# A two-layer transformer block on eight cores: the first norm subtracts only the mean ahead of the turn, and small VectorE blocks change places

## What was changed

The first norm of each sequence (`ln1`) subtracts only the mean before the turn (`centred`). What it leaves out is brought in later: V is multiplied by the inverse deviation of its token as it is copied out of PSUM, and the mean squares of Q and K get EPS * (var + EPS) of their token in place of EPS. In the prologue the norm of the gate vector `u`, its scaling, its turn and its columns move behind the first one to two chunks of K. In the iterations the ALiBi columns, the comparison of experts, the routing weights, `al`, `wT`, `gate 8`, `up 8`, and the rounding of `sel` change places; three of the V copies of the first iteration go from VectorE to ScalarE; a table load stands at the head of slot 4 of the second iteration. The order of the loads from HBM stays.

```diff
-    [("tq", 4), ("tk", 4), ("ty", 1), ("v1", 1), ("al", 1), ("v1", 2), ("v1", 3)],
+    [("tq", 4), ("tk", 4), ("ty", 1), ("v1", 1), ("v1", 2), ("v1", 3), ("al", 1)],
...
-    [("tq", 0), ("tk", 0), ("ty", 5), ("ty", 6), ("v0", 1), ("al", 0), ("v0", 2), ("v0", 3)],
+    [("tq", 0), ("tk", 0), ("ty", 5), ("ty", 6), ("v0", 1), ("v0", 2), ("v0", 3), ("al", 0)],
...
-    [("tq", 7), ("tk", 7), ("ty", 4), ("gate", 6), ("up", 6), ("wT", 0), ("gate", 7), ("up", 7), ("gate", 8), ("up", 8)],
-    [("ty", 5), ("ty", 6), ("wbc", 0), ("wbc", 1), ("wbc", 2)],
+    [("tq", 7), ("tk", 7), ("ty", 4), ("gate", 6), ("up", 6), ("gate", 7), ("up", 7)],
+    [("ty", 5), ("gate", 8), ("up", 8), ("ty", 6), ("wT", 0), ("wbc", 0), ("wbc", 1), ("wbc", 2)],
...
+def v_on_scalar(t, kind, i):
+    return t != 0 or kind == "v1" and i > 0
...
             ln_rsqrt("ln1", -1, 1)
-            pool.wait_ge(u_var, 1)
-            pool.tensor_tensor(u_norm[:, 2:3], u_norm[:, 1:2], neg_half[0:H, 0:1], ALU.pow).then_inc(u_rnorm, 1)
...
             pool.memset(al[:, :, :], 0.0).then_inc(pads_ready, 1)
+            pool.wait_ge(u_var, 1)
+            pool.tensor_tensor(u_norm[:, 2:3], u_norm[:, 1:2], neg_half[0:H, 0:1], ALU.pow).then_inc(u_rnorm, 1)
...
-                if kind in ("v0", "v1") and t != 0:
+                if kind in ("v0", "v1") and v_on_scalar(t, kind, i):
...
-                                   ACT.Copy).then_inc(v_ready, 1)
+                                   ACT.Copy, scale=v_scale[t + off][:, i:i + 1]).then_inc(v_ready, 1)
...
                 for m in range(PAIRS):
+                    if t == 0 and m == 7:
+                        sel_rounded()
+                    if t == 1 and m == 4:
+                        act.preload_act_table_set("exp_and_others")
...
-                    if t == 0 and m == GU_SLOT:
-                        sel_rounded()
...
                 elif kind == "xT":
-                    if t >= 0:
-                        pe.wait_ge(ln_out["ln1"], nth(t, off, 1, 0))
                     for n in range(NT):
-                        if t == -1:
-                            pe.wait_ge(first_normed, n + 1)
+                        pe.wait_ge(centred_tile, nth(t, off, NT, n))
                         last = pe.transpose(w[:, n * P:(n + 1) * P], normed[:, n, :], ident[:, :])
...
-                    if (kind, i) == ("xT", 0):
+                    if (kind, i) == ("qk0", 1):
                         turn_u()
...
+            def centred(t, off):
+                dve.wait_ge(ln_aggr["ln1"], nth(t, off, NT, NT - 1))
+                for i in range(NT):
+                    dve.tensor_scalar(normed[:, i, :], xin[:, i, :], ln_mv["ln1"][:, i, 0:1], None,
+                                      ALU.subtract).then_inc(centred_tile, 1)
+
+            def eps_of_rows(t, off):
+                dve.tensor_scalar(eps_rows[:, :, 0], ln_mv["ln1"][:, :, 1], EPS, EPS, ALU.add, ALU.mult).then_inc(eps_ready, 1)
...
             ln_statistics("ln1", rows(xin), -1, 1)
-            dve.wait_ge(u_in, 32)
-            ...
-            dve.memset(u_cols[:, :], 0.0)
-            dve.wait_ge(ln_rstd["ln1"], 1)
-            for n in range(NT):
-                dve.tensor_scalar(normed[:, n, :], xin[:, n, :], ln_mv["ln1"][:, n, 0:1], ln_rs["ln1"][:, n:n + 1],
-                                  ALU.subtract, ALU.mult).then_inc(first_normed, 1)
-            dve.sem_inc(ln_out["ln1"], 1)
+            centred(-1, 1)
+            eps_of_rows(-1, 1)
             split_w("k", 0)
...
-                dve.tensor_scalar(msq[:, :, :], ssq[:, is_q, :, :], 1.0 / D, EPS, ALU.mult, ALU.add).then_inc(msq_ready, 1)
+                dve.scalar_tensor_tensor(out=msq[:, :, :], in0=ssq[:, is_q, :, :], scalar=1.0 / D,
+                                         in1=eps_rows[:, :, :].to_broadcast([P, NT, HG]), op0=ALU.mult,
+                                         op1=ALU.add).then_inc(msq_ready, 1)
...
             def prologue():
-                unit_u()
...
                     if (kind, i) == ("xT", 0):
                         split_w("q", 0)
+                        norm_of_u()
+                    if (kind, i) == ("qk0", 0):
+                        unit_u()
+                    if (kind, i) == ("qk0", 1):
+                        u_columns()
+                    if (kind, i) == ("qk0", 2):
                         query_scale()
-                        u_columns()
-                    if (kind, i) == ("qk0", 1):
                         omega_slopes()
...
             def iteration(t):
...
-                    if t == 1 and m == 6:
-                        route_weights(t, -1, chain)
...
                         if kind == "tk":
...
+                            if t == 0 and m == 3:
+                                alibi_columns(t, 0, 1)
+                            if t == 0 and m == 7:
+                                alibi_columns(t, 1, 0)
+                            if t == 1 and m == 6:
+                                route_compare(t, -1, chain)
+                                route_experts(t, -1, chain)
...
+                    if t == 1 and m == 6:
+                        route_weights(t, -1, chain)
...
-                    if t == 0 and m == 2:
-                        alibi_columns(t, 0, 1)
-                    if t == 0 and m == 6:
-                        alibi_columns(t, 1, 0)
                     if t == 0 and m == 3:
-                        ln_apply("ln1", normed, rows(xin), t, 1)
+                        centred(t, 1)
+                        eps_of_rows(t, 1)
...
-                    if t == 1 and m == 5:
-                        route_compare(t, -1, chain)
-                        route_experts(t, -1, chain)
```

More of the change, by code:

```diff
@@ L249, in build @@
         ln_rs = {n: sb(f"{n}_rstd", [P, NT]) for n in ln_st}
+        v_scale = [ln_rs["ln1"], sb("v_scale1", [P, NT])]
+        eps_rows = sb("eps_rows", [P, NT, 1])
         soft = r_ga[:, :, :, :].rearrange("p n g k -> p n (g k)")
@@ L316, in build @@
         proj_copied = sem("proj_copied")
-        first_normed = sem("first_normed")
+        centred_tile = sem("centred_tile")
         wqk_ready = sem("wqk_ready")
@@ L333, in build @@
         ln_out = {n: sem(f"{n}_applied") for n in ln_st}
+        eps_ready = sem("eps_rows_ready")
         xT_turned = sem("xT_turned")
@@ L558, in ln_rsqrt @@
                 pool.wait_ge(ln_eps[name], nth(t, off, 1, 0))
-                pool.tensor_tensor(ln_rs[name][:, :], ln_ve[name][:, :], neg_half[:, 0:NT],
-                                   ALU.pow).then_inc(ln_rstd[name], 1)
+                root = v_scale[t + off] if name == "ln1" else ln_rs[name]
+                pool.tensor_tensor(root[:, :], ln_ve[name][:, :], neg_half[:, 0:NT], ALU.pow).then_inc(ln_rstd[name], 1)
             ln_rsqrt("ln1", -1, 1)
-            pool.wait_ge(u_var, 1)
-            pool.tensor_tensor(u_norm[:, 2:3], u_norm[:, 1:2], neg_half[0:H, 0:1], ALU.pow).then_inc(u_rnorm, 1)
             for g in range(2):
@@ L781, in piece @@
                                    ACT.Copy).then_inc(proj_copied, 1)
-                if kind in ("v0", "v1") and t != 0:
+                if kind in ("v0", "v1") and v_on_scalar(t, kind, i):
                     g = int(kind[1])
                     act.wait_ge(v_proj, nth(t, off, N_V, g * NT + i))
+                    act.wait_ge(ln_rstd["ln1"], nth(t, off, 1, 0))
                     if i == 0 and not first_head(t, off):
                         act.wait_ge(y_ready, nth(t, off, H, HG * (g + 1) - 1 - H))
+                    if (t, kind, i) == (0, "v1", 1) or (t, kind, i) == (1, "v1", 0):
+                        act.wait_ge(v_ready, nth(t, off, N_V, g * NT + i - 1))
                     act.activation(vg[g][:, i, 0:HG * VW].rearrange("p (h d) -> p h d", d=VW)[:, :, 0:D],
                                    bank(t, kind, i)[:, :].rearrange("p (h d) -> p h d", d=D),
-                                   ACT.Copy).then_inc(v_ready, 1)
+                                   ACT.Copy, scale=v_scale[t + off][:, i:i + 1]).then_inc(v_ready, 1)
                 if kind == "xT":
@@ L1301, in _ @@
             ln_statistics("ln1", rows(xin), -1, 1)
-            dve.wait_ge(u_in, 32)
-            step(dve.tensor_tensor(u_sq[:, :], u_heads[:, :], u_heads[:, :], ALU.mult))
-            step(dve.tensor_reduce(u_norm[:, 0:1], u_sq[:, :], AX_X, ALU.add))
-            dve.tensor_scalar(u_norm[:, 1:2], u_norm[:, 0:1], NORM_FLOOR ** 2, None, ALU.max).then_inc(u_var, 1)
-            dve.memset(u_cols[:, :], 0.0)
-            dve.wait_ge(ln_rstd["ln1"], 1)
-            for n in range(NT):
-                dve.tensor_scalar(normed[:, n, :], xin[:, n, :], ln_mv["ln1"][:, n, 0:1], ln_rs["ln1"][:, n:n + 1],
-                                  ALU.subtract, ALU.mult).then_inc(first_normed, 1)
-            dve.sem_inc(ln_out["ln1"], 1)
+            centred(-1, 1)
+            eps_of_rows(-1, 1)
             split_w("k", 0)
@@ L1319, in query_scale, with norm_of_u @@
```

(21 more changed lines are left out.)

## The computation

```
def _layernorm(x, axis=-1, eps=1e-05):
    m = jnp.mean(x, axis=axis, keepdims=True)
    v = jnp.var(x, axis=axis, keepdims=True)
    return (x - m) / jnp.sqrt(v + eps)
...
def _rmsnorm(x, w):
    var = jnp.mean(jnp.square(x), axis=-1, keepdims=True)
    return x * jax.lax.rsqrt(var + EPS_RMS) * w
...
# attention: x (16, 512, 128), H = 16 heads of D = 64, EPS_RMS = 1e-05
q, k, v = ((x @ W).reshape(B, T, H, D) for W in (Wq, Wk, Wv))
q = _rmsnorm(q, q_rms_w)
k = _rmsnorm(k, k_rms_w)
omega_eff = jax.nn.softplus(omega) * slopes
u_n = u / jnp.maximum(jnp.linalg.norm(u, axis=-1, keepdims=True), U_L2_EPS)
gate = jax.nn.softplus(jnp.einsum('bthd,hd->bht', k, u_n) / math.sqrt(D))
bias = -dist[None, None] * omega_eff[None, :, None, None] * gate[:, :, None, :]
scores = jnp.einsum('bihd,bjhd->bhij', q, k) * scale + bias      # causal
y = jnp.einsum('bhij,bjhd->bihd', softmax(scores), v).reshape(B, T, H * D)
return y @ Wproj
...
# experts: 16 of width 64 in 4 groups, 2 groups and then 4 experts kept by rank, and a shared one of 128
h = jax.nn.silu(x @ gate_w.T) * (x @ up_w.T)
...
x = x + _layernorm(attention(_layernorm(x)))
x = x + _layernorm(experts(_layernorm(x)))
```

## The kernel as it stood

| | before |
|---|---|
| median of three runs | 253.86 us |
| lowest and highest | 253.08, 277.93 us |
| the profiled execution | 254.71 us |
| span of its slowest core (core 7) | 253.0 us |
| spans of the other cores | 250.4 to 252.0 us |
| mean granted clock, by core | 0.974 to 0.989 |

### Its profile

How to read it: one execution, slowest core, us unless ns; L and a number is a source line. 1 busy time by engine, 2 the same in 40 slices (tenths; PEclk the granted TensorE clock), 3 DMA queues, 4 the chain that set the end, 5 groups by cost and what they waited for, 6 DMA issues and landing times.

```text
span 253.0 us, 6675 instructions; the slowest of 8 cores (250.4 to 253.0 us)
## 1 busy us (share of the span) xinstructions
PE 228.7 (90%) x2675; PEld 188.9 (75%) x2675; DVE 176.8 (70%) x494; ACT 142.5 (56%) x309; POOL 58.4 (23%) x114
## 2 busy tenths in 40 slices
PE   0497999996999999799999999899989999999892
PEld 0385677975788787677898788678767888998691
DVE  2669698777667758758726895688985468577943
ACT  3398888682668878349736756935454221425120
POOL 1550763210121320203021322303020213100142
PEclk9999999996799999799999999999999999999997
DMA  4698001000000000000000000000000000000011
GB/s 119 226 300 235 3 0 44 3 3 0 1 3 3 4 1 3 0 3 3 3 0 3 1 3 3 1 3 3 0 3 3 1 3 0 3 0 0 4 41 41
DMA packets 5550, 6.76 MB, mean 27 GB/s; under 512 B 1200, under 2 KB 3632, under 8 KB 5520
## 3 DMA queue, kind: packets, MB, share of 16 engines
q1 hardware_dynamic: 5168, 6.06, 8.3%
q10 hardware_dynamic: 352, 0.28, 0.3%
HBM read 5.82 MB, written 0.52 MB: 25 GB/s over the span
## 4 chain that ended last, share of the span: by engine, by line
PE 69%; DVE 17%; ACT 5%; issue 4%; POOL 2%; DMA 1%; POOLq 0%; DVEq 0%; ACTq 0%
PE ps_scores L958 13%; PE ps_work L989 13%; PE ps_work L932 6%; PE ps_work L933 5%; PE ps_work L934 5%; PE ps_work L939 5%; PE ps_scores L966 3%; PE ps_work L1130 3%; PE ps_work L997 3%; PE ps_work L1070 3%; PE ps_work L1195 2%; PE ps_scores L1139 2%; DMA xin<-in_x 1%; ACT sq L762 1%; DVE th L1583 1%
## 5 line engine op out<-in xcount | busy, mean ns | idle before, releaser
L700 ACT ACTIVATE probs<-ps_scores 128x384 f32<-128x384 f32 (+1 forms) x96 | 43.6, 533 | 27.3 <-PE ps_scores L966 27.2
L587 POOL TENSOR_SCALAR_AFFINE_SELECT probs<-probs 128x384 f32<-128x384 f32 x64 | 30.3, 506 | 115.2 <-ACT probs L700 115.2
L989 PE MATMUL ps_work<-v,probs 128*64 128x66 f32 x1280 | 40.9, 223 | 0.0
L989 PEld LDWEIGHTS ps_work<-v,probs 128*64 128x64 f32 x1280 | 38.7, 138 | 2.8 <-issue 2.7
L958 PE MATMUL ps_scores<-q_lo,k_hi 64*128 64x256 f32 (+2 forms) x128 | 29.1, 449 | 0.1
L1405 DVE TENSOR_REDUCE ssq<-sq 128x8 f32<-128x512 f32 x32 | 21.4, 681 | 9.8 <-ACT sq L762 9.3
L1418 DVE TENSOR_TENSOR qk<-qk,rms 128x512 f32<-128x512 f32 x32 | 23.7, 778 | 0.1
L932 PE MATMUL ps_work<-w_lo,xT_hi 128*128 128x512 f32 x48 | 22.7, 472 | 1.0 <-ACT xT_hi L793 1.0
L958 PE MATMUL ps_scores<-q_hi,k_hi 64*128 64x256 f32 (+2 forms) x128 | 21.3, 327 | 0.0
L958 PE MATMUL ps_scores<-q_hi,k_lo 64*128 64x256 f32 (+2 forms) x128 | 21.2, 327 | 0.0
L762 ACT ACTIVATE sq<-ps_work 128x512 f32<-128x512 f32 x32 | 19.6, 613 | 2.8 <-PE ps_work L934 1.3
(11 more groups left out here) (212 smaller groups left out, 462.8 us busy)
## 6 DMA issues: line engine op xcount, KB each, us to landing
hT<-in_gate_up_T SPq DMA_DIRECT2D x3, 256.0 KB, 7.3
dn<-in_down_T SPq DMA_DIRECT2D x1, 576.0 KB, 9.6
xin<-in_x SPq DMA_DIRECT2D x2, 256.0 KB, 3.7
hT<-in_Wk SPq DMA_DIRECT2D x2, 256.0 KB, 5.9
hT<-in_Wq SPq DMA_DIRECT2D x2, 256.0 KB, 7.5
probs<-in_WkT SPq DMA_DIRECT2D x1, 512.0 KB, 7.3
hT<-in_Wv SPq DMA_DIRECT2D x2, 256.0 KB, 7.6
wp<-in_Wproj SPq DMA_DIRECT2D x1, 512.0 KB, 9.9
```

The lines of the kernel that those rows point to most:

```text
L587: last = pool.affine_select(out=v, in_=v, compare_op=ALU.is_ge, fill=0.0, base=0, pattern=[[0, len(cols)], [1, P]], channel_multiplier=-1)
L700: act.activation(pr[2 * (m % 2) + b][:, c0:c0 + n], ps_s[(3 * m + k) % 2][b][:, skipped:skipped + n], ACT.Exp).then_inc(exp_ready, 1)
L989: last = pe.matmul(y[rows_, i * P:i * P + VW], pr[h % 4][:, at:at + P // 2], vg[g][:, j, c:c + VW], start=(j == 0), stop=(j == i))
```

## Expected

Away from its ends the kernel was taken to be bound by TensorE, its waits and the low clock behind them. Start, first batch and second batch: 253.9 - 1.2 - 6.5 - 0.8 = 245.4 us, range 242.0 to 250.5.

## On the chip

The kernel now needs 0.53% more time.

| | before | after |
|---|---|---|
| median of 20 runs, us | 253.85 | 255.94 |
| lowest | 252.72 | 252.74 |
| ratio, with its 95% interval | 1 | 1.0053 (1.0030 to 1.0076) |
| profiled execution, us | 254.71 | 255.95 |
| span of its slowest core | 253.0 | 254.2 |

A forecast was written before the change was run, and what follows sets the result against it.

The forecast's parts named there:

- The start loses the two GpSimd steps, 1.2 us.: First norm's chain at the start: two GpSimd steps, 0.20 and 1.03 us, leave it; nearly 1.5 us with handovers, 1.2 counted.
- a late weight could only eat up part of the gain: At the start, late constants or weights may take part of nearly 1.5 us, so 1.2 us was counted.
- The columns no longer stand ahead of the heads, so 6.5 of 8.3 us are gained.: First batch, ALiBi columns behind the next pair's turns: waits 1.96 + 1.67 and low clock 3.0 + 1.7 us, 6.5 counted.
- 3.0 + 1.7 us of low clock.: First batch, TensorE behind the two y_pair waits: granted clock 0.50 for 6 us and 0.66 for 5 us loses this.
- 0.8 us in the second batch.: Second batch: expert comparison moved, routing weights behind SiLU products, table load ahead of exponentials; 0.8 us, without its own row.
- The forecast of the whole.: Whole kernel: from 253.9 to 245.4 us, range 242.0 to 250.5; faster by over 2%: 0.80.
- The way to the slower side: Columns leave new low-clock waits; selection-table rounding and table load each open a bubble: 259.5 us; over 2% slower: 0.03.

## Review

### Why the prediction was wrong

The main cause of the measured outcome: the change put a wait among the first chunks of matrix products, and on some of the eight cores TensorE worked at half its pace for 10 us and more afterwards. Before, TensorE turned the gate vector ahead of its first chunk. In the changed kernel it turns it between the second and the third, and VectorE handles the vector only behind the low part of Wq, a load that was rounded at 8.0 us on one core and at 10.25 us on another. TensorE waited for it there on every core, 0.3 to 2.5 us. On three of eight cores the products then ran 0.43 us apart, not 0.23, until 23 to 29 us, where all were done with that pace at 14 to 16 us before, and these three began their scores at 30.9 to 32.9 us, where all began at 26.7 to 28.9 us before. The slowest of the eight sets the time. With the vector's norm and scaling alone moved ahead of Wq, the ratio to the kernel before fell from 1.0053 to 0.9985. With five products that nothing reads in front of the vector's turn, which keep TensorE busy there, all cores began at 26.6 to 27.8 us and the ratio was 1.0004.

The late weight is only one part of the wait. On the two cores with the longest waits, 1.5 and 2.5 us, about 1 us was VectorE's scaling of the vector, which took 1.3 us instead of 0.3. Nor does the length of the wait say which core turns slow: one of the three late cores had waited 0.3 us, as long as cores that began on time. Two of the three (first scores at 30.9 and 32.1 us) stayed at the slow pace of the start until 23 and 24 us; the third (32.9 us) had left it, and its granted clock fell to 0.50 at 15.9 us for 13.7 us.

Point by point:

- **"The start loses the two GpSimd steps, 1.2 us."** Right about the first norm: the turn of the input starts at 6.5 us in core 7 instead of 8.3. Half of the forecast gain reached the first scores of the five cores without the long slow pace: 26.9 us on average, where the eight cores before had 27.5. The step that failed is that a late weight could only eat up part of the gain. In its place the wait between the chunks cost up to 5.6 us (core 7, 27.2 to 32.9), most of it by the slow pace that followed.
- **"The columns no longer stand ahead of the heads, so 6.5 of 8.3 us are gained."** This is the step that failed by most. The waits of 1.96 and 1.67 us for y_pair, the scaled outputs of the heads, near 59 and 103 us became waits of 1.7 and 2.0 us for the columns' turn. TensorE ran out of V products and waited for the columns, as VectorE has the same work in the slot either way. With the columns put back the total was 3.7 us again, under the other name, and the ratio 1.0072 instead of 1.0053, with overlapping intervals. Work that is only moved within the engine that the other one waits for does not leave the path.
- **"3.0 + 1.7 us of low clock."** Mis-sized. It was read from core 7, the only one of the eight with a low stretch behind both waits; its first one lasted 6.8 us. Five cores had one of 3.4 us there, which costs half its length, 1.7 us, and seven of eight had none at the second place. In the changed kernel the slot of the first place is 1.7 us shorter on a typical core (13.3 to 11.6 us), but this is not the columns' doing alone: with them put back it took 11.8 us on four of eight cores. Behind the moved waits the low clock came back in 6 of 16 cases (8 cores, two places), at about 1.5 us each. With TensorE kept busy at the start, seven products that nothing reads, placed into each of these waits, took the low stretches at the first place from six cores to none and brought the mean core from 249.4 to 248.3 us. So the link between idle time and low clock that the prediction used is shown there. Its size was wrong, and so was the end of the waits.
- **"0.8 us in the second batch."** Right in size: 1.1 us came out of slot 4 of the second batch, 13.9 to 12.8 us, and the moved experts and routing weights took 3.3 us out of one slot and put 3.4 us into the last slot and the tail. No run isolates the table load, but the traces fit it: before, the load of 1.28 us stood right ahead of the first gate on ScalarE, and TensorE waited 0.9 us for what is made from it; after, the load stands near the head of the slot and the wait is gone.
- **The forecast of the whole.** The best core, without the long slow pace and without low stretches before its last 2 us, had a span of 246.4 us, some 248 us as a device time; 245.4 us was out of reach even for it. And the metric is the slowest of eight, and the change widened their spread: over all runs compared the mean core took 250.4 us before and after, while the slowest core of a run went from 251.7 to 253.2 us.
- **The way to the slower side** named new waits at the columns, which came, and two bubbles from the rounding of the selection table and the table load, which did not. The start, which made the kernel slower, was not among its causes.

The Trainium skill, TensorE: Matmul & The Clock Gate, section "What's actually happening", says that the number of slow products at a start varies from run to run, "depending on the HAM phase at kernel start". The traces agree and show more: with the same program two chunks ran slow on core 5 and eight on core 2. The same section puts the price of the ramp at under 1% of a typical kernel. On core 5 that holds: 6 products, each 0.20 us longer, are 1.2 us. On core 2 it does not: 24 such products are 4.8 us, 1.9% of its 252.4 us.

What stays open: why, behind equal waits, the clock falls on some cores and not on others; and whether the turn between the chunks costs anything without a wait, since the two runs that differ in it, both with the vector ready early, gave 0.9985 (turn between the chunks) and 0.9997 (turn ahead of them) with overlapping intervals. On core 1 of the changed kernel a wait of 0.3 us was enough for first scores at 30.9 us, on core 5 the same wait did no harm.

### What to carry to other kernels

Before a small block is moved behind others on an in-order engine, look at what those others wait for: here it was a load that was ready 2 us later on one core than on another, and the slowest core sets the time. When another engine waits for a block, moving the block within its engine only renames the wait, unless the waiting engine has work of its own to fill the gap. Size a clock term from all cores, not from the one that the page shows.

### What the runs showed of the hardware

The granted clock of the records does not show the slow pace of a start: in core 5 of the changed kernel it reads 1.00 from 8 to 15 us, while the products of its first two chunks are 0.43 us apart. On core 2 it shows nothing below 1.00 before 250 us, though 24 products ran 0.43 us apart until 24 us. It read 0.54 on core 7 from 15 to 25 us, after the pace had already risen once.

Keeping TensorE busy with results that nobody reads can pay: 5 + 14 products of 128x512 more, and the ratio to the kernel before goes from 1.0053 to 0.9933. They have to run in the idle time. Put into the kernel before with a PSUM bank that itself was waited for, 14 such products ran behind the waits, and the ratio was 1.0134.

The scaling of the gate vector, 16x64 elements, took 0.27 us on core 5 and 1.32 us on core 7, where GpSimd began a 128x512 operation 0.07 us before it and followed with another. On core 2 it met the same two operations and took 1.33 us; on the other six cores it took 0.26 to 0.34 us. The Trainium skill, GPSIMD Engine Reference, section "Key points", says that the two engines share their SBUF interfaces and contend when a VectorE instruction has two SBUF inputs, as this one has. The trace fits; no run isolates it.
